# First row pair of a graph layer by halves of x instead of by row tiles, and VectorE's opening in another order

## The chip, the cores and the metric

The kernel runs on one core of a Trainium2 chip. The metric is the device time of one execution in microseconds (us), lower is better. A run's time is a little longer than the span of its trace, which goes from the first to the last instruction.

## The reference

A graph layer and a mixture-of-experts layer stand behind each other, over 4096 rows of 256 numbers. What matters here is the first:

```python
xn  = layernorm(x)                          # (4096, 256)
msk = adj > 0                               # (4096, 4096)
head = msk / max(sqrt(sum(msk, -1)), 1e-12)
inc = adj + head
x = x + (inc @ xn) / sum(inc, -1)
# then: x + expert network of layernorm(x), the best 2 of 8 experts for each row
```

For each row tile of 128 rows, `inc @ xn` is a sum over 4096 columns of `adj`, so every row tile needs all of the normalised x.

## The kernel before

**Precision by halves.** Numbers of 32 bits go through TensorE as a high and a low part of 16 bits. The normalised x is kept as `ch` (high, with a column of ones for the row sums) and `cl` (low), 32 tiles of 128 rows each. A piece of `adj` is kept as `high`, `low` and `mask`.

**Units.** The rows go in 16 pairs of two row tiles (u = 0, 1). Of each tile the 4096 columns are cut into two halves (h = 0, 1). One tile and one half make a unit: 128 rows by 2048 columns, 1 MB of `adj`, 16 column tiles with five matmuls each (L995 to L999), 80 matmuls. A pair has four units, k = 0 to 3, before in the order (u, h) = (0,0), (0,1), (1,0), (1,1). Each unit needs three tiles made from its `adj` slot: `high` by ScalarE (L532, `make_high`), `mask` (L705, `make_mask`) and `low` (L709, `make_low`, which reads `high`) by VectorE. There are four slots of `adj` and two buffers of each made tile, taken by k % 2. Unit h = 0 of a tile needs x groups 0 and 1 (`ch` and `cl`), unit h = 1 groups 2 and 3. PSUM `acc[u]` holds a tile's sums, which ScalarE copies out (`copy_sums`, L548) when both its units are done.

**The opening.** x comes in four groups of eight tiles, `group_stats` (L687) takes statistics of a group on VectorE, `group_scales` (L693 to L698) turns those of two groups into scale and shift. ScalarE applies them to groups 0 and 2 (`norm`, L519), VectorE to groups 1 and 3 (L831). ScalarE makes `ch` of each group (`cur_high`, L526). `cl` comes from GpSimd for groups 0 to 2 (L445) and from VectorE for group 3 (L851). TensorE waits for `cl` of group 0, runs 12 warming matmuls (L974) whose result nobody uses, and then unit 0.

**What sets the order.** Every engine works through its own queue in the order written out by hand. On VectorE before (L835 to L855): statistics and scales of x's first half, `norm(1)`, mask of unit 0, statistics and scales of x's second half, low of unit 0, `norm(3)`, mask and low of unit 1, `cl` of group 3, then mask, low and a weight's low part (L715) for each of units 2 and 3. On ScalarE (body(0), L564 to L589): `norm(0)`, `cur_high(0)`, high of unit 0, `cur_high(1)`, high of unit 1, `norm(2)`, `cur_high(2)`, `cur_high(3)`, a weight's high part (`weight_high`, L541; it waits for all four `cl`, since the weights lie where x lay), high of unit 2, `copy_sums` of tile 0, high of unit 3, a weight's high part. On GpSimd: `cl` of groups 0, 1, 2. SyncE loads the slots in the order of k, and a slot is loaded again for the next pair once its low part is made.

Of the kernel before, what the change touches and what calls it, by code (L numbers as in the profile page):

```python
# [29 lines left out]
N, D, DFF, E, K = 4096, 256, 1024, 8, 2  # L30
# [9 lines left out]
LNT = NT // LNG  # L40
# [25 lines left out]
def moe_gnn_kernel(nc, x, adj_u, w_all, b1_t, b2_r, rw_t, out):  # L66


    with ExitStack() as ctx:
# [23 lines left out]
        adj_sb = upper[:, 0:4 * 2 * UNIT].bitcast(F32).rearrange("p (k n) -> p k n", k=4)  # L93
# [5 lines left out]
        high, low, mask = parts[0:2], parts[2:4], parts[4:6]  # L99
# [160 lines left out]
        def wait(eng, s, value):  # L260

            if isinstance(value, int) and value <= 0:
                return
            eng.wait_ge(s, value)
# [18 lines left out]
        def pairs(eng, body, *phases):  # L283
# [3 lines left out]
            for first, last in phases or [(2, NPAIR)]:  # L287
                with eng.Fori(first, last) as i:
                    body(i)

        def at_least(i, n):

            return not isinstance(i, int) or i >= n
# [4 lines left out]
        @block.sync  # L298
        def _(sp):
            def load_unit(i, k):  # L300
                sp.dma_start(adj_sb[:, k, :],
                             adj_u[bass.ds(i, 1), k].rearrange("a p n -> p (a n)")).then_inc(adj_in[k], 16)

            def load_x(i):
                sp.dma_start(xt[:, :, :], x[bass.ds(i * 2 * P, 2 * P), :].rearrange("(u p) d -> p u d", u=2)
# [207 lines left out]
        @block.scalar  # L513
        def _(act):
            def norm(g):

                act.wait_ge(stats_ready, g // 2 + 1)
                for t in range(g * LNT, (g + 1) * LNT):
                    ins = act.activation(xall[:, t, :], xall[:, t, :], ACT.Identity, bias=shift[:, t:t + 1],  # L519
                                         scale=rstd[:, t:t + 1])  # L520
                ins.then_inc(ln_ready[g], 1)

            def cur_high(g):
                act.wait_ge(ln_ready[g], 1)
                sl = slice(g * LNT, (g + 1) * LNT)
                act.activation(ch[:, sl, 0:D], xall[:, sl, :], ACT.Copy).then_inc(ch_ready, 1)  # L526

            def make_high(i, k):
                n = 4 * i + k
                wait(act, adj_in[k], 16 * (i + 1))  # L530
                wait(act, unit_done, n - 1)
                act.activation(high[k % 2], adj_sb[:, k, :], ACT.Copy, scale=ADJ_UP).then_inc(high_ready, 1)  # L532

            def weight_high(i, v, upper_half):

                wait(act, wchunk_in[v], 16 * (i + 1))
                if not upper_half:
                    wait(act, cl_ready, LNG)
                elif not (isinstance(i, int) and i == HM):
                    wait(act, wsplit_out[v], 32 * (i - HM))  # L540
                act.activation(split_parts(i, v, upper_half)[0], stage[:, v, :], ACT.Copy,  # L541
                               scale=W_UP).then_inc(whigh_ready, 1)

            def copy_sums(i, u):

                wait(act, unit_done, 4 * i + 2 * u + 2)
                wait(act, num_ready, i)
                act.activation(sums[:, u, :, 0:D + 1], acc[u][:, :, 0:D + 1], ACT.Copy).then_inc(sums_ready, 1)  # L548

            def rows_high(i):  # L550
                wait(act, xn_ready, i + 1)
                wait(act, rows_out, 32 * i)
                act.activation(xnt_hl[:, :, 0:D], xnt[:, :, :], ACT.Copy, scale=CUR_UP).then_inc(rows_high_ready, 1)

            def copy_turned(i):
                wait(act, turn_ready, i + 1)
                wait(act, logits_ready, i)
                act.activation(xnT[:, :], turned, ACT.Copy).then_inc(xnT_ready, 1)

            def exps(i):  # L560
                wait(act, z_ready, i + 1)
                act.activation(ez[:, :, :], z[:, :, :], ACT.Exp).then_inc(exp_ready, 1)

            def body(i, upper_half=False):  # L564
                first = not at_least(i, 1)
                if first:
                    norm(0)
                    cur_high(0)
                make_high(i, 0)
                if at_least(i, 2):  # L570
                    exps(i - 2)
                if first:
                    cur_high(1)
                else:
                    copy_sums(i - 1, 1)
                make_high(i, 1)
                if first:
                    norm(2)
                    cur_high(2)
                    cur_high(3)  # L580
                weight_high(i, 0, upper_half)
                make_high(i, 2)
                if not first:
                    rows_high(i - 1)
                copy_sums(i, 0)
                make_high(i, 3)
                if not first:
                    copy_turned(i - 1)
                weight_high(i, 1, upper_half)  # L589

            body(0)
            body(1)
            with act.Fori(2, HM) as i:
                body(i)
            body(HM, upper_half=True)
            with act.Fori(HM + 1, NPAIR) as i:
                body(i, upper_half=True)
            exps(NPAIR - 2)
            copy_sums(NPAIR - 1, 1)
            rows_high(NPAIR - 1)  # L600
            copy_turned(NPAIR - 1)
            exps(NPAIR - 1)

            def hidden(m, b):

                j = 2 * m + b
                e = act.value_load(tile_expert[0:1, bass.ds(j, 1)], min_val=0, max_val=E - 1)
                for q in range(4):
                    wait(act, h1_ready, 4 * j + q + 1)
                    wait(act, hl_ready, 4 * j + q - 3)  # L610
                    for f in range(2 * q, 2 * q + 2):
                        ins = act.activation(h32[:, f * TT:(f + 1) * TT],  # L612
                                             h1[q][:, (f % 2) * TT:(f % 2 + 1) * TT], ACT.Relu,
                                             scale=H_UP / (W_UP * CUR_UP), bias=b1[:, bass.ds(e * FC + f, 1)])
                    ins.then_inc(relu_ready, 1)

            def x_parts(m, b):
                j = 2 * m + b
                wait(act, xt_ready, j + 1)
                wait(act, h1_ready, 4 * (j - 1))  # L620
                act.activation(xs[b], xT[b], ACT.Copy).then_inc(xs_ready, 1)

            act.wait_ge(small_in, 48)
            act.activation(b1[:, :], b1[:, :], ACT.Copy, scale=H_UP).then_inc(b1_ready, 1)
            act.wait_ge(b1_ready, 1)
            act.wait_ge(tiles_ready, 2)
            x_parts(0, 0)
            hidden(0, 0)
            x_parts(0, 1)
            with act.Fori(0, LAST - 1) as m:  # L630
                hidden(m, 1)
                x_parts(m + 1, 0)
                hidden(m + 1, 0)
                x_parts(m + 1, 1)
            hidden(LAST - 1, 1)
            x_parts(LAST, 0)
            hidden(LAST, 0)
# [6 lines left out]
        def _(dve):  # L644
# [191 lines left out]
            group_stats(1)  # L836
            group_scales(0)
            norm(1)
            make_mask(0, 0)
            group_stats(2)  # L840
            group_stats(3)
            group_scales(1)
            make_low(0, 0)
            norm(3)
            make_mask(0, 1)
            make_low(0, 1)

            sl = slice((LNG - 1) * LNT, LNG * LNT)
            dve.wait_ge(ch_ready, LNG)
# [118 lines left out]
        def _(pe):  # L968
# [10 lines left out]

            def unit(i, k):  # L980

                n, t, u, h = 4 * i + k, 2 * i + k // 2, k // 2, k % 2
                wait(pe, high_ready, n + 1)
                wait(pe, mask_ready, n + 1)
                wait(pe, low_ready, n + 1)
                if h == 0:
                    wait(pe, sums_ready, t - 1)
                for jj in range(UJ):
                    jt = h * UJ + jj
                    if isinstance(i, int) and i == 0 and k < 2 and jt % LNT == 0:  # L990
                        pe.wait_ge(cl_ready, jt // LNT + 1)
                    s = slice(jj * P, (jj + 1) * P)
                    a, m = acc[u][:, 0, :], acc[u][:, 1, :]
                    on, off = jt == 0, jt == NT - 1
                    pe.matmul(a[:, 0:D + 1], high[h][:, s], ch[:, jt, 0:D + 1], start=on, stop=False)  # L995
                    pe.matmul(a[:, 0:D], high[h][:, s], cl[:, jt, :], start=False, stop=False)  # L996
                    pe.matmul(a[:, 0:D + 1], low[h][:, s], ch[:, jt, 0:D + 1], start=False, stop=off)  # L997
                    pe.matmul(m[:, 0:D + 1], mask[h][:, s], ch[:, jt, 0:D + 1], start=on, stop=False)  # L998
                    ins = pe.matmul(m[:, 0:D], mask[h][:, s], cl[:, jt, :], start=False, stop=off)  # L999
                ins.then_inc(unit_done, 1)  # L1000

            def turn(pair):
# [147 lines left out]
```

## Time and profile before

| what | before |
|---|---|
| median of 3 runs (lowest to highest) | 1122.36 us (1120.16 to 1122.94) |
| the profiled execution | 1119.38 us, span 1117.6 us |
| TensorE busy | 1023.4 us, 92% of the span |
| VectorE, ScalarE, GpSimd busy | 734.7, 373.2, 313.3 us |
| first 36.5 us | TensorE busy 4.5 us (the warming matmuls) |
| 36.5 to 640 us, the graph layer | TensorE busy 587.0 us |

The profile's views that are used: the busy times and the chain of work that ended last on the profile's page; the waits by engine; the timeline, where a row gives start, duration, engine, line and tiles, and in brackets the idle time before it with what ended it; and tables by stretch, where the granted clock of TensorE is 1.00 at 2.4 GHz and 0.50 at 1.2 GHz. A row with "x8" merges eight instructions.

### The profile page before, as it was taken

What the parts mean: (1) busy time and instruction counts of PE and PEld (TensorE: products, weight loads), DVE (VectorE), ACT (ScalarE), POOL (GpSimd) and SP (SyncE); (2) the same over time, 40 slices, a digit from 0 to 9 for tenths busy, and PEclk for the clock granted to TensorE, in tenths of its full rate; (3) what the DMA queues carried; (4) which work ended last, traced back from release to release, by engine and by line L of the source; (5) the groups of instructions that cost most, each with busy time, mean ns of one, the idle gap of its engine ahead of it and who ended that gap; (6) DMA issues with size and microseconds to landing.
All of it is one profiled execution on the core that took longest, in us unless ns stands there. A gap on an engine that the chain in (4) does not pass through costs nothing.

```text
span 1117.6 us, 28492 instructions
## 1 busy us (share of the span) xinstructions
PE 1023.4 (92%) x9470; PEld 912.1 (82%) x9471; DVE 734.7 (66%) x1848; ACT 373.2 (33%) x550; POOL 313.3 (28%) x244
## 2 busy tenths in 40 slices
PE   0899999999999999999999308999999999999994
PEld 0688888888888888888888207998989899998993
DVE  7757787788778877788777424565656555565652
ACT  4333332333233323333332004343434333343430
POOL 2300011111111121111120122545454454545443
PEclk9899999999999999999999659999999999999997
DMA  9355446554556457644754202462232323322222
GB/s 348 145 188 180 143 125 204 178 176 132 161 181 209 165 169 245 220 151 149 249 178 160 76 3 43 84 164 47 47 52 42 52 45 51 50 47 51 43 43 29
DMA packets 60554, 140.34 MB, mean 126 GB/s; under 512 B 13552, under 2 KB 40432, under 8 KB 51184
## 3 DMA queue, kind: packets, MB, share of 16 engines
q1 hardware_dynamic: 43424, 119.15, 32.2%
q0 software_dynamic: 17104, 20.85, 11.4%
q8 instruction: 15, 0.25, 0.1%
q14 instruction: 11, 0.09, 0.0%
HBM read 112.06 MB, written 27.92 MB: 125 GB/s over the span
## 4 chain that ended last, share of the span: by engine, by line
PE 89%; DMA 6%; DVE 3%; issue 2%; ACT 0%; POOLq 0%; SPq 0%; POOL 0%; DVEq 0%; ACTq 0%
PE PS L995 10%; PE PS L998 10%; PE PS L996 10%; PE PS L997 10%; PE PS L999 10%; PE PS L1067 6%; PE PS L1068 6%; PE PS L1069 6%; PE PS L1097 6%; PE PS L1098 6%; PE PS L1096 6%; DMA table<-entry,slots 4%; PE PS L1080 2%; PE PS L1019 1%; DMA out<-stage,dest 1%
## 5 line engine op out<-in xcount | busy, mean ns | idle before, releaser
L995 PE MATMUL PS<-R,W 128*128 128x257 f16 x1024 | 280.2, 274 | 4.6 <-DVE W L709 4.6
L998 PE MATMUL PS<-R,W 128*128 128x257 f16 x1024 | 280.1, 274 | 0.0
L997 PE MATMUL PS<-R,W 128*128 128x257 f16 x1024 | 280.1, 274 | 0.0
L996 PE MATMUL PS<-R,W 128*128 128x256 f16 x1024 | 279.8, 273 | 0.0
L999 PE MATMUL PS<-R,W 128*128 128x256 f16 x1024 | 279.7, 273 | 0.0
L454 POOL DMA_INDIRECT table<-entry,slots x64 | 87.0, 1360 | 530.4 <-DMA table<-entry,slots 255.7
L612 ACT ACTIVATE R<-PS,b 128x256 f32<-128x256 f32 x312 | 131.0, 471 | 252.7 <-PE PS L1069 252.7
L489 POOL DMA_INDIRECT out<-stage,dest x78 | 131.5, 1686 | 205.9 <-DMA out<-stage,dest 108.9
L709 DVE SCALAR_TENSOR_TENSOR W<-W 128x2048 f16<-128x2048 f32 x64 | 146.6, 2290 | 45.7 <-ACT W L532 45.7
L532 ACT ACTIVATE W<-W 128x2048 f16<-128x2048 f32 x64 | 122.0, 1906 | 162.5 <-PE PS L999 162.5
L1067 PE MATMUL PS<-R,W 128*128 128x256 f16 x624 | 170.1, 273 | 3.1 <-issue 1.6
L1097 PE MATMUL PS<-W,R 128*128 x624 | 170.1, 273 | 0.0
L1096 PE MATMUL PS<-W,R 128*128 x624 | 170.1, 273 | 0.0
L1068 PE MATMUL PS<-R,W 128*128 128x256 f16 x624 | 170.1, 273 | 0.0
L1098 PE MATMUL PS<-W,R 128*128 x624 | 170.1, 273 | 0.0
L1069 PE MATMUL PS<-R,W 128*128 128x256 f16 x624 | 170.1, 273 | 0.0
L995 PEld LDWEIGHTS PS<-R,W 128*128 128x128 f16 x1024 | 101.6, 99 | 17.2 <-issue 5.1
L705 DVE TENSOR_SCALAR W<-W 128x2048 bf16<-128x2048 f32 x64 | 78.9, 1232 | 50.3 <-PE PS L999 50.2
L914 DVE TENSOR_TENSOR R<-R 128x512 f16<-128x512 f32 x156 | 108.0, 693 | 5.4
L997 PEld LDWEIGHTS PS<-R,W 128*128 128x128 f16 x1024 | 100.4, 98 | 12.8
L999 PEld LDWEIGHTS PS<-R,W 128*128 128x128 bf16 x1024 | 100.4, 98 | 12.7
L998 PEld LDWEIGHTS PS<-R,W 128*128 128x128 bf16 x1024 | 100.4, 98 | 11.9
(136 smaller groups left out, 1244.5 us busy)
## 6 DMA issues: line engine op xcount, KB each, us to landing
W<-adj_u SPq DMA_DIRECT2D x64, 1024.0 KB, 6.2
stage<-w_all SPq DMA_DIRECT2D x32, 512.0 KB, 6.5
W<-w_split SPq DMA_DIRECT2D x8, 1024.0 KB, 5.4
W<-x SPq DMA_DIRECT2D x4, 1024.0 KB, 10.6
xt<-x SPq DMA_DIRECT2D x16, 256.0 KB, 9.0
xn_rows<-xnt_hl SPq DMA_DIRECT2D x16, 256.0 KB, 6.5
out<-x1t SPq DMA_DIRECT2D x16, 256.0 KB, 7.7
w_split<-stage_h SPq DMA_DIRECT2D x16, 256.0 KB, 4.5
```

Of the source, the lines that this page charges most:

```text
L709: dve.scalar_tensor_tensor(low[k % 2], adj_sb[:, k, :], ADJ_UP, high[k % 2], ALU.mult, ALU.subtract).then_inc(low_ready, 1)
L995: pe.matmul(a[:, 0:D + 1], high[h][:, s], ch[:, jt, 0:D + 1], start=on, stop=False)
L996: pe.matmul(a[:, 0:D], high[h][:, s], cl[:, jt, :], start=False, stop=False)
L997: pe.matmul(a[:, 0:D + 1], low[h][:, s], ch[:, jt, 0:D + 1], start=False, stop=off)
L998: pe.matmul(m[:, 0:D + 1], mask[h][:, s], ch[:, jt, 0:D + 1], start=on, stop=False)
L999: ins = pe.matmul(m[:, 0:D], mask[h][:, s], cl[:, jt, :], start=False, stop=off)
L1067: pe.matmul(o, w1h, x_high, start=(c == 0), stop=False)
L1068: pe.matmul(o, w1h, x_low, start=False, stop=False)
L1069: ins = pe.matmul(o, w1l, x_high, start=False, stop=(c == DC - 1))
L1096: pe.matmul(o, hh[b][:, fs], w2h, start=(f == 0), stop=False)
L1097: pe.matmul(o, hl[b][:, fs], w2h, start=False, stop=False)
L1098: ins = pe.matmul(o, hh[b][:, fs], w2l, start=False, stop=(f == FC - 1))
```

## The change

In the first pair alone the units go in the order (0,0), (1,0), (0,1), (1,1): both tiles' first halves, then both second halves. `place_of(i, k)` gives (u, h) for it. The slot and the buffers go by k as before, the loads take the piece of `adj` that belongs to the new place. TensorE's waits for `cl` move with it: groups 0 and 1 are waited for in the first unit, groups 2 and 3 in the third. Tile 0 is complete after the third unit, tile 1 after the fourth, so `copy_sums` of the first pair waits for these, and on ScalarE it stands behind the high part of unit 3 instead of ahead of it. On VectorE mask and low of units 0 and 1 both stand ahead of the statistics of x's second half.

```diff
+        def place_of(i, k):
+            if isinstance(i, int) and i == 0:
+                return k % 2, k // 2
+            return k // 2, k % 2
             def load_unit(i, k):
-                sp.dma_start(adj_sb[:, k, :],
-                             adj_u[bass.ds(i, 1), k].rearrange("a p n -> p (a n)")).then_inc(adj_in[k], 16)
+                u, h = place_of(i, k)
+                sp.dma_start(adj_sb[:, k, :], adj_u[bass.ds(i, 1), 2 * u + h].rearrange("a p n -> p (a n)")
+                             ).then_inc(adj_in[k], 16)
...
             def copy_sums(i, u):
-                wait(act, unit_done, 4 * i + 2 * u + 2)
+                wait(act, unit_done, u + 3 if isinstance(i, int) and i == 0 else 4 * i + 2 * u + 2)
...
                 make_high(i, 2)
-                if not first:
+                if first:
+                    make_high(i, 3)
+                    copy_sums(i, 0)
+                else:
                     rows_high(i - 1)
-                copy_sums(i, 0)
-                make_high(i, 3)
-                if not first:
+                    copy_sums(i, 0)
+                    make_high(i, 3)
                     copy_turned(i - 1)
                 weight_high(i, 1, upper_half)
...
             group_scales(0)
             norm(1)
-            make_mask(0, 0)
+            for k in range(2):
+                make_mask(0, k)
+                make_low(0, k)
             group_stats(2)
             group_stats(3)
             group_scales(1)
-            make_low(0, 0)
             norm(3)
-            make_mask(0, 1)
-            make_low(0, 1)
...
-                n, t, u, h = 4 * i + k, 2 * i + k // 2, k // 2, k % 2
+                u, h = place_of(i, k)
+                n, t, b = 4 * i + k, 2 * i + u, k % 2
...
-                    if isinstance(i, int) and i == 0 and k < 2 and jt % LNT == 0:
+                    if isinstance(i, int) and i == 0 and u == 0 and jt % LNT == 0:
                         pe.wait_ge(cl_ready, jt // LNT + 1)
...
-                    pe.matmul(a[:, 0:D + 1], high[h][:, s], ch[:, jt, 0:D + 1], start=on, stop=False)
+                    pe.matmul(a[:, 0:D + 1], high[b][:, s], ch[:, jt, 0:D + 1], start=on, stop=False)
```

The other four matmuls take buffer `b` instead of `h` in the same way.

## Rows read from the trace of the kernel before

**Rows 1.** The chain of work that ended last, by engine (profile's page).

```profile
PE 89%; DMA 6%; DVE 3%; issue 2%; ACT 0%; POOLq 0%; SPq 0%; POOL 0%; DVEq 0%; ACTq 0%
```

**Rows 2.** Waits of TensorE, 36 to 600 us: in total, times, longest.

```profile
PE PS L995 <- DVE W L709: 4.6, 1, 4.6
```

**Rows 3.** Timeline of TensorE: warming, first matmul of the first, third and fifth unit.

```profile
27.38 4.50 PE L974 MATMUL PS<-R,ident 128*128 128x512 f16 x12 [27.38 <-POOL R L445]
...
36.52 0.38 PE L995 MATMUL PS<-R,W 128*128 128x257 f16 x1 [4.64 <-DVE W L709]
...
56.33 0.27 PE L995 MATMUL PS<-R,W 128*128 128x257 f16 x1
...
73.87 0.27 PE L995 MATMUL PS<-R,W 128*128 128x257 f16 x1
```

**Rows 4.** Timeline of VectorE, 19.7 to 54 us.

```profile
19.70 1.22 DVE L705 TENSOR_SCALAR W<-W 128x2048 bf16<-128x2048 f32 x1
20.83 5.32 DVE L687 BATCH_NORM_STATS2 stats<-W 128x6 f32<-128x256 f32 x16
26.18 1.17 DVE L693 BATCH_NORM_AGGREGATE mv<-stats 128x2 f32<-128x6 f32 x16
27.38 3.91 DVE L695 TENSOR_SCALAR var<-mv 128x16 f32<-128x16 f32 x1
31.33 0.17 DVE L673 TENSOR_SCALAR rstd<-var 128x16 int32<-128x16 int32 x1
...
33.84 0.18 DVE L698 SCALAR_TENSOR_TENSOR shift<-mv,rstd 128x16 f32<-128x16 f32 x1
33.93 2.29 DVE L709 SCALAR_TENSOR_TENSOR W<-W 128x2048 f16<-128x2048 f32 x1
...
39.85 2.28 DVE L709 SCALAR_TENSOR_TENSOR W<-W 128x2048 f16<-128x2048 f32 x1
46.17 2.29 DVE L851 TENSOR_TENSOR R<-W,R 128x2048 f16<-128x2048 f32 x1 [4.03 <-POOL R L445]
48.38 1.22 DVE L705 TENSOR_SCALAR W<-W 128x2048 bf16<-128x2048 f32 x1
51.45 2.29 DVE L709 SCALAR_TENSOR_TENSOR W<-W 128x2048 f16<-128x2048 f32 x1 [1.85 <-ACT W L532]
```

**Rows 5.** Timeline of ScalarE, 22 to 52 us.

```profile
22.99 1.89 ACT L532 ACTIVATE W<-W 128x2048 f16<-128x2048 f32 x1
24.79 1.89 ACT L526 ACTIVATE R<-W 128x2048 f16<-128x2048 f32 x1
26.59 1.89 ACT L532 ACTIVATE W<-W 128x2048 f16<-128x2048 f32 x1
34.05 4.04 ACT L519 ACTIVATE W<-W,shift,rstd 128x256 f32<-128x256 f32 x8 [5.56 <-DVE shift L698]
38.12 3.71 ACT L526 ACTIVATE R<-W 128x2048 f16<-128x2048 f32 x2
48.56 1.06 ACT L541 ACTIVATE W<-stage 128x1024 f16<-128x1024 f32 x1 [6.73 <-DVE R L851]
49.52 1.89 ACT L532 ACTIVATE W<-W 128x2048 f16<-128x2048 f32 x1
```

**Rows 6.** GpSimd's three low parts: durations (min, median, max), then their timeline.

```profile
L445 POOL TENSOR_TENSOR R<-W,R x3: 4052/4063/5961, 23.2 to 40.1; 128x2048 f16<-128x2048 f32 x3
...
23.18 8.08 POOL L445 TENSOR_TENSOR R<-W,R 128x2048 f16<-128x2048 f32 x2 [18.30 <-ACT R L526]
40.10 5.96 POOL L445 TENSOR_TENSOR R<-W,R 128x2048 f16<-128x2048 f32 x1 [8.85 <-ACT R L526]
```

**Rows 7.** By stretch: width, busy (count) of five engines, granted clock, DMA share, GB/s.

```profile
34.00:35.00 1.00, 0.00 (x0) 0.00 (x0) 1.00 (x2) 0.95 (x2) 0.00 (x0) 0.68 0.00 0
36.50:41.10 4.60, 4.58 (x22) 3.26 (x23) 4.60 (x10) 4.57 (x6) 0.99 (x1) 0.50 0.65 228
41.10:50.00 8.90, 8.90 (x83) 7.89 (x82) 4.46 (x3) 2.17 (x3) 4.97 (x1) 1.00 0.32 120
```

More of the change, by code:

```diff
@@ L994, in unit @@
                     on, off = jt == 0, jt == NT - 1
-                    pe.matmul(a[:, 0:D + 1], high[h][:, s], ch[:, jt, 0:D + 1], start=on, stop=False)
[L996 to L999, printed above, removed]
+                    pe.matmul(a[:, 0:D + 1], high[b][:, s], ch[:, jt, 0:D + 1], start=on, stop=False)
+                    pe.matmul(a[:, 0:D], high[b][:, s], cl[:, jt, :], start=False, stop=False)
+                    pe.matmul(a[:, 0:D + 1], low[b][:, s], ch[:, jt, 0:D + 1], start=False, stop=off)
+                    pe.matmul(m[:, 0:D + 1], mask[b][:, s], ch[:, jt, 0:D + 1], start=on, stop=False)
+                    ins = pe.matmul(m[:, 0:D], mask[b][:, s], cl[:, jt, :], start=False, stop=off)
                 ins.then_inc(unit_done, 1)
```

## The prediction, before the change was run

> **What bounds the kernel now.** First the chain of work that ended last: 89% of it is TensorE [rows 1]. Then TensorE's waits from 36 to 600 us, the whole graph layer but its tail: one wait, 4.6 us long, ahead of its very first matmul, for the low part of unit 0 [rows 2]. From there on it never waits for data. So what happens in the opening reaches the end in full, if it moves the point from which TensorE runs without a stop. The steps between the graph layer and the experts, and the experts, follow from TensorE's and VectorE's last pair and move along.
>
> In the opening the reader is to see three things. TensorE warms from 27.38 to 31.88, idles 4.64 and starts unit 0 at 36.52; its third unit starts at 56.33, 0 us late [rows 3]. The clock, full at the end of the warming, falls between 34 and 35 (0.68 in that stretch), and the first 4.6 us of unit 0 run at 0.50, 1.2 GHz [rows 7]. At full clock two units take 73.87 - 56.33 = 17.54 from the third unit's first matmul to the fifth's; the first two took 56.33 - 36.52 = 19.81 [rows 3], so the cold start cost 2.27. Third, what is ready for the third unit: its low part ends at 51.45 + 2.29 = 53.74 [rows 4], and 0.30 lies between the end of a low part and the matmul (36.22 to 36.52 at unit 0), so it could have started at 54.04. Started it has at 56.33: x's second half, which leads to that low part, has 2.3 us of slack and no more.
>
> **What the change removes.** Low 0 no longer stands behind the second half's statistics. High 0 ends at 22.99 + 1.89 = 24.88 [rows 5]; if nothing else were in the way, low 0 could end at 27.2 instead of 36.22. TensorE then goes from its warming into unit 0 at 31.88, 4.64 us earlier and with the clock up: 4.64 + 2.27 = 6.9 us won at the start. The second unit now needs groups 0 and 1 only.
>
> **What it moves.** The statistics of x's second half (5.32 us), the aggregates and scales, and all that follow, now stand behind low 0, mask 1 and low 1. Call T the time at which these statistics start (20.83 before). Low 1 needs high 1, which ends at 26.59 + 1.89 = 28.48 [rows 5], so T is at least 28.55 + 2.29 - 0.09 = 30.75 (one VectorE row starts about 0.09 before the one ahead of it ends [rows 4]): 10 us later than before, against 2.3 us of slack.
>
> From T to the third unit, by the durations of before:
> - Statistics to shift: 33.84 + 0.18 - 20.83 = 13.19, less the stall in the row at 27.38 (3.91 where its neighbour of the same size takes 0.17, so 3.74) = 9.45 [rows 4].
> - Shift to the start of GpSimd's `cl` of group 2, over `norm(2)` and `cur_high(2)` on ScalarE: 40.10 - 34.02 = 6.08 [rows 5, 6].
> - `cl` of group 2: 4.06. Its 5.96 before held 1.9 us behind low 1 on VectorE, which is gone from there [rows 6].
> - To `cl` of group 3 on VectorE 46.17 - 46.06 = 0.11, and from its start over the weight's high part and high 2 on ScalarE to the end of low 2: 53.74 - 46.17 = 7.57 [rows 4, 5]. ScalarE's `weight_high` waits for all four `cl`, and high 2 is queued behind it, so nothing of unit 2 gets ahead of this.
> - Low 2 to the matmul: 0.30.
>
> Sum: 9.45 + 6.08 + 4.06 + 0.11 + 7.57 + 0.30 = 27.57. The third unit starts at T + 27.6.
>
> **T, and who holds up whom.** The trace shows that GpSimd's subtractions and some VectorE work exclude each other: the tiny row at 27.38 takes 3.91 and ends when GpSimd's second subtraction does, at 31.26, and GpSimd's third, asked at 40.10 while low 1 ran on VectorE until 42.13, takes 5.96 instead of 4.06 [rows 4, 6]. Statistics and aggregates run beside GpSimd undisturbed. In the new order low 0 is asked at 24.95, in the middle of GpSimd's first subtraction (23.18 to 27.23), so it waits to 27.23. Then three courses:
> - Low 0 next (27.23 to 29.52), then GpSimd's second, which has been waiting since (29.52 to 33.58), then mask 1 (1.22) and low 1 (2.29) less the overlaps: T = 36.9. If GpSimd's second goes ahead of low 0, it comes out the same: 31.3 + 2.29 + 1.22 + 2.29 less the overlaps = 36.9.
> - VectorE keeps its turn for low 0, mask 1 and low 1: 27.23 + 5.80 less overlaps gives T = 32.8, and GpSimd goes at 32.9 beside the statistics.
> - The low part isn't held up at all: T = 30.75.
>
> I take the first. It needs only that whoever has waited longer goes first, and both observed conflicts ended with the waiting engine served when the other's instruction ended. The Trainium skill (SBUF — State Buffer, section Who interferes with whom) says that a VectorE instruction with two SBUF inputs contends with a GpSimd instruction that reads SBUF, that the pair of ports is held for a whole instruction, and that issue order decides who blocks. By that rule, the trace agrees (5.96 against 4.06), and T comes out at 36.9; without it at 30.75.
>
> **The sum.** TensorE finishes the first two units at 31.88 + 17.54 = 49.4 and then waits for T + 27.57 = 64.5, some 15 us. In the rows of before the clock had fallen 2 to 3 us after the warming ended, so it falls again here, and the third unit pays the cold start, 2.27 as in unit 0 [rows 7]. From the third unit on all runs as before: 64.5 + 2.27 - 56.33 = +10.4 us. The 6.9 us won at the start vanish in the wait. By the profiled execution 1119.38 + 10.4 = 1129.8; it lies 3.0 under the median shown, so the forecast for the median is 1122.36 + 10.4 = 1132.8 us.
>
> **Costed at nothing.** High 3 ahead of `copy_sums` of tile 0: high 3 gets earlier against TensorE, `copy_sums` moves 8.8 later, to the end of the third unit, and the weight's high part (1.06) and the next pair's first high queue behind it. That high is made some 1.6 us later than before against the units (the copy and the weight, 0.6 + 1.06, now lie ahead of it), its low some 2.4 us ahead of TensorE's need, by the same durations as before; if that cover failed, the cost would be a wait of about 1 us at the fifth unit, between 0 and 2. `acc[0]` is free in time, since the fourth unit (8.8 us) lies behind the copy. The loads have the same size and order; the next pair's slots 0 and 1 are asked for at 29.5 and 37 instead of 36.2 and 42.1, those of 2 and 3 later by the shift, each far ahead of use. The matmuls and all other instructions are the same, in another order.
>
> **The rivals.**
> - VectorE keeps its turn (T = 32.8): 60.4 + 2.27 - 56.33 = +6.3, 1128.6. For it speaks that VectorE's rows follow each other without a gap; against it that GpSimd will have waited 2.3 us by then. Chance 0.24.
> - The low part isn't held up (T = 30.75): 58.3 + 2.27 - 56.33 = +4.2, 1126.6. The row of 5.96 speaks against it. Chance 0.06.
> - The other side: the second half is in time and the start is won, -6.9, 1115.5. It decides at T + 27.57 <= 49.4, T <= 21.9; the time breaks even at T = 26.5. For it would have to be that high 1 or the chain behind T is far shorter than in the trace; high 1 alone puts T at 30.75. Chance 0.04.
> - The clock isn't lost in the wait: 2.27 less in each case; with the third rival +2.0, 1124.4, no change. The fall at 34 to 35 speaks against it. Chance 0.07, with all else that comes out near nothing.
> - The forecast: 0.59.
>
> **How the numbers follow.** The range takes in the rivals at 1128.6 and 1126.6, with the spread of the runs shown (-2.2, +0.6) at either end taken as about 1: 1125.6 to 1134.5, which leaves out 0.11 and what I have not seen. About 0.3% (3.4 us) is what a measurement of this kernel can tell from no change. Slower holds the forecast, the first rival and most of the second: 0.88; within it 0.08; faster 0.04.
>
> **What would show it.** Right: TensorE's first unit at about 32 without a cold stretch, a wait of 9 to 15 us ahead of its third unit for L709, a clock of 0.50 behind it, the statistics of the second half at about 37 (33 in the rival), GpSimd's second low part or VectorE's low 0 stretched by the other. Wrong: no wait ahead of the third unit, or statistics that start before 28.

## The result

The changed kernel takes 1129.82 us (median of 5 runs, 1128.14 to 1133.44), the kernel before beside it 1121.37 (1120.16 to 1122.94). The ratio is 1.0076, 95% interval 1.0056 to 1.0097: slower by 6.3 to 10.9 us, 8.5 in the middle. Its profiled execution took 1128.14 us, with a span of 1126.4 against 1117.6, so 8.8 us longer. No instruction was added (28492 in both); TensorE is busy for 1023.6 us against 1023.4.

The line numbers of the changed kernel are seven to nine higher: the units' matmuls are L1004 to L1008, mask L714, low L718, statistics L696, GpSimd's subtraction L452, ScalarE's high part L539; in the kernels of the experiments they shift by a few more. TensorE's waits, as in [rows 2] in total, times, longest; this is the only one of its units in the whole graph layer:

```profile
PE PS L1004 <- DVE W L718: 13.6, 1, 13.6
```

Timeline of TensorE in the changed kernel (start, duration): warming, first matmul of the first unit, end of the second unit, first matmuls of the third, fourth and fifth; [rows 3] has those of before.

```profile
26.90 5.28 PE L982 MATMUL PS<-R,ident 128*128 128x512 f16 x12 [26.90 <-POOL R L452]
31.98 0.42 PE L1004 MATMUL PS<-R,W 128*128 128x257 f16 x1
...
49.70 0.27 PE L1008 MATMUL PS<-R,W 128*128 128x256 f16 x1
63.56 0.37 PE L1004 MATMUL PS<-R,W 128*128 128x257 f16 x1 [13.59 <-DVE W L718]
...
73.84 0.27 PE L1004 MATMUL PS<-R,W 128*128 128x257 f16 x1
...
82.62 0.27 PE L1004 MATMUL PS<-R,W 128*128 128x257 f16 x1
```

The reader is to see that the first unit starts 4.54 us earlier (31.98 against 36.52) without an idle gap behind the warming, that two units are done at 49.97 instead of about 56.5, and that the third then waits 13.59 us. The fifth unit starts at 82.62 against 73.87: 8.75 us later, which is the whole difference of the spans. Behind it nothing more is lost or won.

VectorE in the changed kernel, from mask 0 to the statistics and from `cl` of group 3 to low 2, as in [rows 4]:

```profile
19.22 1.22 DVE L714 TENSOR_SCALAR W<-W 128x2048 bf16<-128x2048 f32 x1
24.44 4.47 DVE L718 SCALAR_TENSOR_TENSOR W<-W 128x2048 f16<-128x2048 f32 x1 [4.01 <-ACT W L539]
28.83 5.08 DVE L714 TENSOR_SCALAR W<-W 128x2048 bf16<-128x2048 f32 x1
33.83 2.28 DVE L718 SCALAR_TENSOR_TENSOR W<-W 128x2048 f16<-128x2048 f32 x1
36.03 5.31 DVE L696 BATCH_NORM_STATS2 stats<-W 128x6 f32<-128x256 f32 x16
...
55.73 2.29 DVE L859 TENSOR_TENSOR R<-W,R 128x2048 f16<-128x2048 f32 x1 [7.54 <-POOL R L452]
57.94 1.22 DVE L714 TENSOR_SCALAR W<-W 128x2048 bf16<-128x2048 f32 x1
61.02 2.29 DVE L718 SCALAR_TENSOR_TENSOR W<-W 128x2048 f16<-128x2048 f32 x1 [1.85 <-ACT W L539]
```

GpSimd in the changed kernel, as in [rows 6]:

```profile
22.70 10.13 POOL L452 TENSOR_TENSOR R<-W,R 128x2048 f16<-128x2048 f32 x2 [17.83 <-ACT R L533]
51.57 4.06 POOL L452 TENSOR_TENSOR R<-W,R 128x2048 f16<-128x2048 f32 x1 [18.75 <-ACT R L533]
```

Low 0 takes 4.47 instead of 2.29: it starts in GpSimd's first subtraction, which takes 4.06 of the row's 10.13 and ends at about 26.76, and low 0 ends 2.15 behind that. Mask 1 takes 5.08 instead of 1.22 and ends 1.08 behind GpSimd's second (22.70 + 10.13 = 32.83). The two subtractions together take 10.13 instead of 8.08, since the second had to wait for low 0. The third, with no such VectorE work beside it, takes 4.06 instead of 5.96. The statistics begin at 36.03 instead of 20.83.

The clock in the changed kernel: two stretches of the wait and one at the start of the third unit (columns as in [rows 7]):

```profile
52.00:53.00 1.00, 0.00 (x0) 0.00 (x0) 0.00 (x0) 1.00 (x1) 1.00 (x1) 1.00 0.00 0
53.00:54.00 1.00, 0.00 (x0) 0.00 (x0) 0.00 (x0) 0.29 (x1) 1.00 (x1) 0.52 0.00 0
63.56:66.40 2.84, 2.83 (x14) 2.01 (x15) 2.84 (x3) 0.00 (x0) 0.00 (x0) 0.50 0.30 46
```

It falls at about 53, 3 us behind the last matmul, and the third unit starts at 1.2 GHz (0.50 to 66.6, 1.00 from 66.7 on). From its first matmul to the fifth unit's are 82.62 - 63.56 = 19.06 us, against 17.54 at full clock: 1.52 lost.

### The profile page after: what moved, and what is told of

Read it like the earlier page. It is cut to its first block, busy times and chain, and to the rows that moved or that the text cites. A ratio compares the mean times of both kernels' runs of the same rounds, so it can differ in the third digit from the quotient of the medians.

```text
span 1126.4 us, 28492 instructions
## 1 busy us (share of the span) xinstructions
PE 1023.6 (91%) x9470; PEld 912.0 (81%) x9471; DVE 737.4 (65%) x1848; ACT 373.0 (33%) x550; POOL 310.3 (28%) x244
## 3 DMA queue, kind: packets, MB, share of 16 engines
q0 software_dynamic: 17104, 20.85, 11.1%
## 4 chain that ended last, share of the span: by engine, by line
PE 86%; DMA 6%; issue 3%; DVE 1%; POOL 1%; ACT 1%; POOLq 0%; SPq 0%; DVEq 0%; ACTq 0%
PE PS L1004 9%; PE PS L1007 9%; PE PS L1006 9%; PE PS L1005 9%; PE PS L1008 9%; PE PS L1076 6%; PE PS L1078 6%; PE PS L1077 6%; PE PS L1107 6%; PE PS L1106 6%; PE PS L1105 6%; DMA table<-entry,slots 4%; PE PS L1089 2%; POOL R L452 1%; PE PS L1028 1%
## 5 line engine op out<-in xcount | busy, mean ns | idle before, releaser
L1004 PE MATMUL PS<-R,W 128*128 128x257 f16 x1024 | 280.0, 273 | 13.6 <-DVE W L718 13.6
L1008 PE MATMUL PS<-R,W 128*128 128x256 f16 x1024 | 279.5, 273 | 0.0
L461 POOL DMA_INDIRECT table<-entry,slots x64 | 84.0, 1312 | 532.6 <-DMA table<-entry,slots 259.7
L718 DVE SCALAR_TENSOR_TENSOR W<-W 128x2048 f16<-128x2048 f32 x64 | 148.8, 2325 | 47.8 <-ACT W L539 47.8
L539 ACT ACTIVATE W<-W 128x2048 f16<-128x2048 f32 x64 | 121.8, 1905 | 157.0 <-PE PS L1008 157.0
L1004 PEld LDWEIGHTS PS<-R,W 128*128 128x128 f16 x1024 | 101.6, 99 | 26.2 <-ACT W L539 13.8
L714 DVE TENSOR_SCALAR W<-W 128x2048 bf16<-128x2048 f32 x64 | 82.7, 1293 | 43.6 <-PE PS L1008 43.5
L1008 PEld LDWEIGHTS PS<-R,W 128*128 128x128 bf16 x1024 | 100.3, 98 | 12.6
```

What stands on the lines that cost most here:

```text
L718: dve.scalar_tensor_tensor(low[k % 2], adj_sb[:, k, :], ADJ_UP, high[k % 2], ALU.mult, ALU.subtract).then_inc(low_ready, 1)
L1004: pe.matmul(a[:, 0:D + 1], high[b][:, s], ch[:, jt, 0:D + 1], start=on, stop=False)
L1008: ins = pe.matmul(m[:, 0:D], mask[b][:, s], cl[:, jt, :], start=False, stop=off)
```

## The experiments

The theory is that the wait ahead of the third unit is T, the start of the second half's statistics, plus a chain of 27.5 us, that GpSimd's second subtraction makes T some 4 us later by holding up mask 1, and that the clock adds a little. The rivals: the order by halves costs by itself; the long VectorE rows have another cause than GpSimd; the clock is not in it. Times are ratios to the kernel before, measured beside it, with the start of the fifth unit in the trace beside them (73.87 before, 82.62 changed).

**Halves alone.** VectorE's opening as before, all else as changed:

```diff
-            for k in range(2):
-                make_mask(0, k)
-                make_low(0, k)
+            make_mask(0, 0)
             group_stats(2)
             group_stats(3)
             group_scales(1)
+            make_low(0, 0)
             norm(3)
+            make_mask(0, 1)
+            make_low(0, 1)
```

> The changed kernel, but VectorE's opening in the order of before: only the units go by halves. Theory (the loss is the wait ahead of the third unit, which goes with the start T of the second half's statistics): T is back at about 20.8, the third unit finds its parts ready, TensorE waits 4.6 us ahead of its first unit and nowhere else, and the time is that of before within 2 us. Rival (the loss comes from the order by halves itself, by the late copy of tile 0 and what queues behind it on ScalarE): it stays about 8 us slower than before, with a wait at the fifth unit or later.

Measured: 0.9999 (0.9975 to 1.0022). TensorE's only wait in the units is the first:

```profile
PE PS L1005 <- DVE W L718: 3.8, 1, 3.8
...
36.43 0.37 PE L1005 MATMUL PS<-R,W 128*128 128x257 f16 x1 [3.84 <-DVE W L718]
```

The interval allows -2.8 to +2.5 us; in the trace the fifth unit starts at 73.17, 0.70 earlier than before, and the span is 0.3 shorter. So the order by halves, with the later copy of tile 0, costs nothing that these runs can tell, and brings nothing by itself. The rival, 8 us slower, falls.

**VectorE's order alone.** The units tile by tile as before, VectorE's opening as changed (`copy_sums` and ScalarE's order as before, too):

```diff
             if isinstance(i, int) and i == 0:
-                return k % 2, k // 2
+                return k // 2, k % 2
```

> The changed kernel's VectorE order, but the units in the order of before, tile by tile. Theory: T stays at about 36.5, the second unit now needs x group 2, whose low part is ready at T + 19.7 = 56.2 where it started at 47.6 before; with the cold start (2.27) behind that wait the time is 56.2 + 2.3 - 47.6 = 10.9 us above before, about 2 us worse than the change. Rival (the order by halves is what costs): no slower than before by more than 2 us, or faster by the early start of TensorE.

Measured: 1.0111 (1.0086 to 1.0137), some 12.4 us. The wait is now ahead of the second unit, for GpSimd's low part of x group 2:

```profile
55.78 0.37 PE L1002 MATMUL PS<-R,W 128*128 128x257 f16 x1 [15.41 <-POOL R L452]
```

The span is 1128.7, 11.1 above before, near the 10.9 worked out. VectorE's order is the loss. The halves take some of it back, 2.3 us by the spans (11.1 against 8.8) and some 4 by the ratios; the two intervals, 9.6 to 15.3 here and 6.3 to 10.9 for the change, overlap, so how much is not settled.

**GpSimd's second subtraction later.** The changed kernel with

```diff
             for g in range(LNG - 1):
                 pool.wait_ge(ch_ready, g + 1)
+                if g == 1:
+                    pool.wait_ge(low_ready, 2)
```

> The changed kernel with one wait more: GpSimd starts its subtraction for x group 1 only when low 1 is made. Theory (mask 1 was held up 3.9 us by that subtraction): mask 1 takes 1.2 us instead of 5.08, T falls by about 3.9, the subtraction runs beside the statistics, and the time falls by as much, to 4 to 5 us above before; TensorE waits about 0.7 us in its first unit. Rival (the long row of mask 1 has another cause, or the statistics slow down beside GpSimd): T and the time stay as in the changed kernel, 8 to 9 us above before.

Measured: 1.0059 (1.0038 to 1.0079). VectorE and GpSimd:

```profile
19.41 1.22 DVE L716 TENSOR_SCALAR W<-W 128x2048 bf16<-128x2048 f32 x1
24.63 4.47 DVE L720 SCALAR_TENSOR_TENSOR W<-W 128x2048 f16<-128x2048 f32 x1 [4.00 <-ACT W L541]
29.02 1.21 DVE L716 TENSOR_SCALAR W<-W 128x2048 bf16<-128x2048 f32 x1
30.16 2.28 DVE L720 SCALAR_TENSOR_TENSOR W<-W 128x2048 f16<-128x2048 f32 x1
32.36 5.31 DVE L698 BATCH_NORM_STATS2 stats<-W 128x6 f32<-128x256 f32 x16
```
```profile
22.89 4.06 POOL L454 TENSOR_TENSOR R<-W,R 128x2048 f16<-128x2048 f32 x1 [18.01 <-ACT R L535]
32.59 4.07 POOL L454 TENSOR_TENSOR R<-W,R 128x2048 f16<-128x2048 f32 x1 [5.63 <-DVE W L720]
```

Mask 1 is back at 1.21, the statistics run beside GpSimd at their 5.31, and from mask 0 to the statistics are 12.95 us instead of 16.81: the 3.9 expected. The third unit starts at 59.90 (waits 9.8 instead of 13.6), the fifth at 79.13, +5.3. So the long mask was GpSimd's. What is left of GpSimd in T is low 0, still 4.47 long behind the first subtraction. The wait of 0.7 us expected in the first unit did not come. The runs, 6.6 above before with an interval from 4.3 to 8.9, hold the 4 to 5 expected and the trace's 5.3, but they overlap those of the change (6.3 to 10.9): it is the trace that shows the gain, not the time.

**A bridge for the clock.** The changed kernel with

```diff
                 if at_least(i, 1):
                     turn(i - 1)
+                if isinstance(i, int) and i == 0:
+                    warm(60)
                 unit(i, 2)
```

> The changed kernel with 60 matmuls of 512 columns that nobody uses between TensorE's second and third unit, about 12.9 us at full clock against a wait of 13.6. Theory (behind that wait the third unit pays for a clock that fell, 2.27 us): the third unit starts at the same time but at full clock, and the time is about 6 us above before instead of 8.5. Rival (the clock costs nothing there, all of it is the wait): unchanged at 8.5 above before.

Measured: 1.0071 (1.0046 to 1.0097), some 8.0 above before (5.2 to 10.9). The bridge and the third unit:

```profile
49.86 13.11 PE L982 MATMUL PS<-R,ident 128*128 128x512 f16 x60
64.26 0.27 PE L1004 MATMUL PS<-R,W 128*128 128x257 f16 x1 [1.29 <-DVE W L718]
```

The third unit runs at full clock from its start (0.27 a matmul) and the fifth starts 17.5 later, at 81.8. The opening of this execution was 0.67 late from mask 0 on (19.89 against 19.22), as x landed later; less that, the bridge brings 82.62 - 81.8 + 0.67 = 1.5 us. That is the clock's share in the changed kernel's trace, not 2.27. About 6 above before was expected, 8.5 by the rival; the interval holds both, so the runs can't tell 1.5 from 0, and the clock's share rests on the traces alone.

**The third unit's parts earlier.** ScalarE makes high 2 ahead of the weight's high part, VectorE mask 2 and low 2 ahead of `cl` of group 3; the changed kernel otherwise:

```diff
                     cur_high(3)
+                if first:
+                    make_high(i, 2)
                 weight_high(i, 0, upper_half)
-                make_high(i, 2)
+                if not first:
+                    make_high(i, 2)
...
             norm(3)
+            make_mask(0, 2)
+            make_low(0, 2)
             sl = slice((LNG - 1) * LNT, LNG * LNT)
...
             for k in (2, 3):
-                make_mask(0, k)
-                make_low(0, k)
+                if k == 3:
+                    make_mask(0, k)
+                    make_low(0, k)
```

> The changed kernel, but the parts of the third unit are made as soon as their buffers are free: its high part ahead of the weight's on ScalarE, its mask and low part ahead of x group 3's low part on VectorE. T stays at about 36. Theory (the wait ahead of the third unit is the length of the chain behind T): the chain is now statistics to shift 9.45, norm and high parts of x 7.7, high 1.9, low 2.3 and 0.3, so the third unit starts at about 57.7 instead of 63.6, and with a cold start of 1.5 to 2.3 the time is about 3 us above before. Rival (something else holds that unit): 8 to 9 us above before, as the changed kernel.

Measured: 1.005 (1.0032 to 1.0068). The third unit:

```profile
57.97 0.38 PE L1011 MATMUL PS<-R,W 128*128 128x257 f16 x1 [8.73 <-DVE W L721]
```

57.7 was expected. The fifth starts at 77.39, +3.5, the span is 4.2 above before, the runs by their ratio 5.6 with an interval from 3.6 to 7.6: more than the 3 expected, less than the rival's 8 to 9. The chain's length behind T is what the unit waits for.

**T earlier as well.** The same, and VectorE's opening mixed:

```diff
-            for k in range(2):
-                make_mask(0, k)
-                make_low(0, k)
+            make_mask(0, 0)
             group_stats(2)
             group_stats(3)
+            make_low(0, 0)
             group_scales(1)
+            make_mask(0, 1)
+            make_low(0, 1)
             norm(3)
```

> As e5, and VectorE's opening mixed: mask 0, statistics of the second half, low 0, scales, mask 1, low 1, the rest. Theory: low 0 is asked at about 25.7 behind the statistics and ends at 28.9 behind GpSimd's first subtraction, so TensorE starts at 32 right behind its warming; the scales stall behind GpSimd's second one to 32.8 and the shift is there at 35.4 instead of 45.5; group 2's low part is ready at 46 to 47 and low 2 at 48.9, ahead of 49.7, when TensorE is done with two units. No wait ahead of the third unit, no cold start: the fifth unit starts at 67.5 instead of 73.9, the time is 6.4 us below before. Rival (the port between VectorE and GpSimd shifts the wait elsewhere, to low 1 or to mask 2): a wait of 2 to 4 us at the second or third unit, 2 to 4 us below before.

Measured: 0.9961 (0.9948 to 0.9975), 4.4 us below before, 2.8 to 5.8 by the interval. VectorE, then GpSimd, then the third and fifth unit:

```profile
20.93 5.32 DVE L699 BATCH_NORM_STATS2 stats<-W 128x6 f32<-128x256 f32 x16
26.17 3.33 DVE L721 SCALAR_TENSOR_TENSOR W<-W 128x2048 f16<-128x2048 f32 x1
29.42 1.15 DVE L705 BATCH_NORM_AGGREGATE mv<-stats 128x2 f32<-128x6 f32 x16
30.61 2.85 DVE L707 TENSOR_SCALAR var<-mv 128x16 f32<-128x16 f32 x1
...
42.01 1.22 DVE L717 TENSOR_SCALAR W<-W 128x2048 bf16<-128x2048 f32 x1
45.87 3.44 DVE L721 SCALAR_TENSOR_TENSOR W<-W 128x2048 f16<-128x2048 f32 x1 [2.64 <-ACT W L539]
```
```profile
42.26 4.90 POOL L452 TENSOR_TENSOR R<-W,R 128x2048 f16<-128x2048 f32 x1 [8.84 <-ACT R L533]
```
```profile
49.56 0.27 PE L1012 MATMUL PS<-R,W 128*128 128x257 f16 x1 [0.36 <-DVE W L721]
...
67.11 0.27 PE L1012 MATMUL PS<-R,W 128*128 128x257 f16 x1
```

TensorE waits 0.36 us ahead of its third unit, at full clock, and reaches the fifth at 67.11, 6.76 earlier than before (6.4 expected; the span is 6.7 shorter). So in the trace the 6.9 us that the prediction saw won at the start reach the end, once x's second half is in time. The runs confirm a gain, but a smaller one: their interval, 2.8 to 5.8, does not reach 6.4, and the profiled execution (1112.63) was the fastest of the six. Where the rest goes is not shown. Nor was it tried whether the halves are needed for the gain: this opening and the early parts were not run with the units tile by tile.

**The mixed opening alone**, on the changed kernel, the third unit's parts late:

> The changed kernel with VectorE's opening mixed as in e6, the parts of the third unit made as late as in the changed kernel. Theory: the shift is there at 35.4, the third unit's parts 18.1 later at 53.5, so TensorE waits 3.8 us ahead of the third unit, and the clock falls at about that length of wait or not: 1.3 to 2.8 us below before. Rival (the start T is not what counts): 8 to 9 us above before.

Measured: 0.9997 (0.9979 to 1.0015). The third unit:

```profile
49.60 0.27 PE L1009 MATMUL PS<-R,W 128*128 128x256 f16 x1
54.23 0.37 PE L1005 MATMUL PS<-R,W 128*128 128x257 f16 x1 [4.36 <-DVE W L718]
...
74.13 0.27 PE L1005 MATMUL PS<-R,W 128*128 128x257 f16 x1
```

T is 20.91 again, and that alone takes the whole loss away. The gain does not come: 1.3 to 2.8 us below before were expected, the trace has the fifth unit 0.26 later and the span 1.5 longer, and the interval, -2.4 to +1.7 us, just reaches into what was expected. The wait came out at 4.36 for 3.8, and it was long enough for the clock to fall, which cost 2.36 us here (54.23 to 74.13 where the fifth starts, less 17.54). The expectation had left open whether it would. The chain behind T is not 27.5 here but 54.23 - 20.91 = 33.3, for low 0 (3.33) and a row of the scales stalled by GpSimd (2.84 instead of 0.17) lie in it: the length of that chain goes with what VectorE and GpSimd do beside it.

**Five warming matmuls instead of 12**, on the kernel with both:

```diff
             pe.wait_ge(cl_ready, 1)
-            warm(12)
+            warm(5)
```

> As e6 with 5 warming matmuls instead of 12. Theory: the first unit starts when low 0 is there, at about 29.2, with the clock still down, does about half its work in that time, and the two units end about 1.3 us earlier, at 48.4; low 2, there at 49.2, then comes last. The time is up to 0.8 us below e6. Rival: the idle time ahead of the first unit resets the clock's rise, which costs 1 to 2 us against e6.

Measured: 0.9950 (0.9937 to 0.9964), 1114.39 us, 5.6 below before. In the trace it is the kernel with both: the first unit starts at 29.76 and two units end at 48.61 (48.4 expected), but the third starts at 49.59 and the span is 1111.1 against 1110.9, since low 2 comes last in either. The intervals of the two overlap, so whether it is faster than the one with 12 stays open; both beat the kernel before and the changed one.

## Why the prediction was right, point by point

- **The time** was 1129.82 for 1132.8. Of the 3.0, 1.7 is the step (10.4 forecast, 8.75 in the trace) and 1.0 the kernel before, whose median came out at 1121.37 instead of 1122.36. The time alone does not decide for the mechanism: the rival in which VectorE keeps its turn, at 1128.6, is nearer to it than the forecast. The trace decides, by T and by the rows of low 0, GpSimd's second subtraction and mask 1.
- **What bounds it** held: only the point from which TensorE runs without a stop moved, and the whole shift (8.75 at the fifth unit) reached the end (8.8). In other kernels the two differ by up to 1.2 us (0.26 and 1.5 with the mixed opening alone), so this holds to about a microsecond.
- **The start** held: unit 0 at 31.98 (31.88 forecast), all but its first matmuls at full clock, two units done at 49.97 (49.4). That the start is off by only 0.1 is in part luck: the warming began 0.48 earlier and its row is 0.78 longer, 5.28 for 4.50.
- **Who holds up whom** held, the first of the three courses: low 0 behind GpSimd's first subtraction, then GpSimd's second, then mask 1. GpSimd's turn came between two VectorE instructions that followed each other without a gap. Holding GpSimd's second back gave the time of the rival with T = 32.8 in the trace (+5.3 and +6.1 of span against +6.3), so that rival's price was about right and its condition was not.
- **T** was 36.03 for 36.9. Of the 0.9, 0.48 is x, which landed earlier in this execution (mask 0 at 19.22 against 19.70 in [rows 4]); the rest is that at each of the three hand-overs the waiting engine's row ends some 0.13 sooner behind the other than its full duration (mask 1 ends 1.08 behind GpSimd's, for 1.22).
- **The chain behind T** was 63.56 - 36.03 = 27.53 for 27.57.
- **The clock** was the term that was mis-sized: 1.52 in the changed kernel, where 2.27 was taken from unit 0 of before. That, 0.75, and T, 0.9, are what lies between the 10.4 forecast and the 8.75 of the trace.
- **Costed at nothing** held: the changed kernel has no wait at the fifth unit, whose low part is made at 80.19, 2.43 ahead of it (2.4 forecast), and the halves alone ran at 0.9999.
- **The other side**, the 6.9 us won, needed T at 21.9 with the chain of the changed kernel; the change was 14 us away from it. The kernel with both reached it in the trace (6.76 at the fifth unit, though 2.8 to 5.8 by the runs) another way, by an earlier shift and a shorter chain behind the shift.

## What to carry to other kernels

Starting the engine that bounds the kernel earlier is worth nothing if the work that was pushed back for it is the next thing it waits for: add up the chain from the pushed step to its first use and compare it with the work that the early start gives the engine to do. Here three steps put ahead cost 15 us of delay on a chain that had 2.3 us of slack. The same early start paid when the pushed steps stayed where they were, only the one needed part went between them and the third unit's parts were made sooner. Count the other engine's queue too: two of the three steps put ahead collided with GpSimd.

## What was not expected of the hardware

- The cost of a cold start varies between traces at the same place: from the third unit's first matmul to the fifth's, less 17.54, it was 1.52 in the changed kernel, 1.69 with GpSimd's second subtraction later, 1.88 with the third unit's parts earlier and 2.36 with the mixed opening alone. At unit 0 it was 2.27 before and 1.65 with the halves alone (36.43 to 55.62), and with VectorE's order alone the second unit took 11.58 us for 8.77, 2.81 more. It is about half of the stretch that the unit ran at 0.50: 4.6 us before [rows 7], 3 us in the changed kernel. What sets the length of that stretch was not tried.
- An idle stretch of 3.84 us (the halves alone, a granted clock of 0.50 from 36.43 to 39.60 behind it) was enough to lose the full clock; one of 1.29 (the bridge, 1.00 behind it) was not.
- GpSimd's instruction that waits gets in between two VectorE instructions in direct succession. In the kernel with both, low 2 itself (a `SCALAR_TENSOR_TENSOR`) took 3.44 beside GpSimd's third subtraction instead of 2.29, and ended 2.15 behind it (42.26 + 4.90 = 47.16 to 49.31), and that subtraction itself took 4.90 instead of 4.06 beside mask 2, which ends at 43.23. With the mixed opening alone, where mask 2 comes later, it took 4.07. GpSimd behind a low part is the 5.96 of [rows 6], so the exclusion holds in either direction for low parts and masks.
